# Candidate bits by four bitwise ands, a split first halving level, and 17 instead of 21 warm-up matmuls

## The diff under test

The bits are no longer normalized and subtracted in turn: each is the and of the number with 8, 4, 2 or 1, and any value but zero counts as set in a predicated copy. The scratch tile `rest` goes. The first level of the first half is done in two parts of four candidates, by ScalarE's copy and by VectorE's predicated copy alike; each level waits for its own bit. Four of the 21 warm-up matmuls are left out.

```diff
-    WARM_UP = 21
+    WARM_UP = 17
...
+        PARTS = [2, 1]
+        CHOSEN_BY = [BITS + PARTS[0] - 1, 2 * BITS + sum(PARTS) - 2]
...
             def odd_blocks(half):
-                act.wait_ge(mix_chosen, (half + 1) * BITS)
+                act.wait_ge(mix_chosen, CHOSEN_BY[half])
...
             for half in range(2):
-                nc.scalar.copy(left[half], choices[:, 0:n, :].unsqueeze(2).to_broadcast([P, n, HG, C]))\
-                  .then_inc(left_copied, 1)
+                for part in range(PARTS[half]):
+                    s = slice(part * n // PARTS[half], (part + 1) * n // PARTS[half])
+                    nc.scalar.copy(left[half][:, s, :, :],
+                                   choices[:, s, :].unsqueeze(2).to_broadcast([P, s.stop - s.start, HG, C]))\
+                      .then_inc(left_copied, 1)
...
             def split_itok():
-                value = itok[:]
                 for i in range(BITS):
-                    weight = CANDIDATES >> (i + 1)
-                    if i > 0:
-                        dve.wait_ge(bits_ready, 2 * i)
-                    nc.vector.tensor_scalar(bit[:, i, :], value, weight, None, ALU.is_ge)\
+                    nc.vector.tensor_scalar(bit[:, i, :], itok[:], CANDIDATES >> (i + 1), None, ALU.bitwise_and)\
                       .then_inc(bits_ready, 1)
-                    if i < BITS - 1:
-                        dve.wait_ge(bits_ready, 2 * i + 1)
-                        nc.vector.scalar_tensor_tensor(out=rest[:, i, :], in0=bit[:, i, :],
-                                                       scalar=-float(weight), in1=value,
-                                                       op0=ALU.mult, op1=ALU.add)\
-                          .then_inc(bits_ready, 1)
-                        value = rest[:, i, :]
...
             def pick_mix(half):
                 groups = slice(half * HG, (half + 1) * HG)
-                for level in range(BITS):
+                done = CHOSEN_BY[half - 1] if half else 0
+                n = CANDIDATES // 2
+                for part in range(PARTS[half]):
+                    s = slice(part * n // PARTS[half], (part + 1) * n // PARTS[half])
+                    dve.wait_ge(left_copied, part + 1 if half == 0 else sum(PARTS))
+                    dve.wait_ge(choices_in[1], 16)
+                    dve.wait_ge(bits_ready, 1)
+                    count = s.stop - s.start
+                    nc.vector.copy_predicated(
+                        left[half][:, s, :, :],
+                        bit[:, 0, groups].unsqueeze(1).unsqueeze(3).to_broadcast([P, count, HG, C]),
+                        choices[:, n + s.start:n + s.stop, :].unsqueeze(2).to_broadcast([P, count, HG, C]))\
+                      .then_inc(mix_chosen, 1)
+                    done += 1
+                for level in range(1, BITS):
                     n = CANDIDATES >> (level + 1)
...
+                    dve.wait_ge(mix_chosen, done)
+                    dve.wait_ge(bits_ready, level + 1)
...
             split_itok()
-            dve.wait_ge(bits_ready, 2 * BITS - 1)
             dve.wait_ge(diag_zeroed, 1)
```

More of the change, by code:

```diff
@@ L90, in adaln_ffn @@
         bit = sb("bit", [P, BITS, GROUPS], I32)
-        rest = sb("rest", [P, BITS, GROUPS], I32)
         at = 0
@@ L1080, in pick_mix @@
             def pick_mix(half):
                 groups = slice(half * HG, (half + 1) * HG)
-                for level in range(BITS):
-                    n = CANDIDATES >> (level + 1)
[L1085 to L1091, removed]
+                done = CHOSEN_BY[half - 1] if half else 0
@@ L1094, in pick_mix @@
                         bit[:, level, groups].unsqueeze(1).unsqueeze(3).to_broadcast([P, n, HG, C]),
-                        upper).then_inc(mix_chosen, 1)
-                dve.wait_ge(mix_chosen, (half + 1) * BITS)
+                        left[half][:, n:2 * n, :, :]).then_inc(mix_chosen, 1)
+                    done += 1
+                dve.wait_ge(mix_chosen, CHOSEN_BY[half])
                 for b in range(0, PER_GROUP, 2):
```

## The program it belongs to

```python
W = weights[condition]                       # weights 16 x 32 x 32, condition: 32 numbers of 0..15
y = einsum('bct,bcd->bdt', x, W)             # x 32 x 32 x 512
def rebuilt(w, base):
    d = w - base
    return base + mean(abs(d)) * sign(d)     # w1, w3: 1792 x 512, w2: 512 x 1792
gate, up = y' @ W1.T, y' @ W3.T              # y' is y as 2 x 256 x 512
out = x + (silu(gate) * up) @ W2.T           # all f32
```

## The kernel as it stood

| | before |
|---|---|
| median of three | 242.44 us |
| profiled execution's own time | 241.96 us |
| its span | 240.2 us |
| PE busy | 236.3 us (98%) |
| DVE busy | 177.5 us (74%) |
| ACT busy | 135.7 us (57%) |
| chain that ended last | PE 98%, DVE 1% |
| of it, warm-up L360 and y matmuls L366 | 3% each |
| granted TensorE clock in every slice | full |
| DMA over the first 28 us, from 4 us on | some 380 to 410 GB/s |

### One profiled run, no edit

One profiled execution on the slowest core, in us unless ns is written; L12 is line 12 of the kernel. 1 busy time (PEld: TensorE's weight loads), 2 busy tenths in 40 slices (PEclk: granted clock), 3 DMA queues, 4 the chain that ended last, 5 costly groups with the idle time before them and its releaser, 6 DMA issues.

```text
span 240.2 us, 2927 instructions
## 1 busy us (share of the span) xinstructions
PE 236.3 (98%) x1092; PEld 197.9 (82%) x1092; DVE 177.5 (74%) x215; ACT 135.7 (57%) x188; POOL 1.2 (0%) x5
## 2 busy tenths in 40 slices
PE   8999999999999999999999999999999999999995
PEld 8998888888887888888888888888888888888884
DVE  4998979996989689799999995796863452523054
ACT  5499988796999879985475641631413131322000
POOL 1000000000000000000000000000000000000000
PEclk9999999999999999999999999999999999999999
DMA  6999901586278946735622202020320760000045
GB/s 192 410 411 408 367 5 20 175 294 215 58 275 316 360 166 205 220 99 228 203 69 83 89 3 87 12 76 0 87 90 0 191 245 3 0 0 0 0 158 194
DMA packets 12510, 36.11 MB, mean 150 GB/s; under 512 B 1360, under 2 KB 2384, under 8 KB 12496
## 3 DMA queue, kind: packets, MB, share of 16 engines
q1 hardware_dynamic: 12352, 35.92, 43.3%
q10 hardware_dynamic: 144, 0.00, 0.0%
HBM read 33.82 MB, written 2.10 MB: 150 GB/s over the span
## 4 chain that ended last, share of the span: by engine, by line
PE 98%; DVE 1%; issue 0%; DVEq 0%
PE psum L471 15%; PE psum L473 15%; PE psum L475 15%; PE psum L567 10%; PE psum L566 10%; PE psum L568 10%; PE psum L366 3%; PE psum L360 3%; PE psum L431 2%; PE psum L432 2%; PE psum L408 2%; PE psum L409 2%; PE psum L394 2%; PE psum L392 2%; PE psum L453 2%; PE psum L451 2%
## 5 line engine op out<-in xcount | busy, mean ns | idle before, releaser
L567 PE MATMUL psum<-w_low,y_high 128*128 128x512 f32 (+1 forms) x114 | 43.9, 385 | 0.0
L568 PE MATMUL psum<-w_high,y_low 128*128 128x512 f32 (+1 forms) x114 | 43.9, 385 | 0.0
L566 PE MATMUL psum<-w_high,y_high 128*128 128x512 f32 (+1 forms) x114 | 43.9, 385 | 0.0
L1060 DVE TENSOR_TENSOR y_low<-hidden,y_high 128x1024 fp32r<-128x1024 f32 x14 | 17.0, 1223 | 25.5 <-ACT y_high L769 25.3
L769 ACT CAST y_high<-hidden 128x1024 fp32r<-128x1024 f32 x14 | 14.7, 1055 | 35.0 <-PE psum L568 35.0
L471 PE MATMUL psum<-y_high,w_high 128*128 128x512 f32 x88 | 34.4, 391 | 0.0
L473 PE MATMUL psum<-y_low,w_high 128*128 128x512 f32 x88 | 34.3, 389 | 0.0
L475 PE MATMUL psum<-y_high,w_low 128*128 128x512 f32 x88 | 34.2, 389 | 0.0
L471 PE MATMUL psum<-y_high,plain_w_high 128*128 128x512 f32 x66 | 25.8, 391 | 0.0
L473 PE MATMUL psum<-y_low,plain_w_high 128*128 128x512 f32 x66 | 25.7, 389 | 0.0
L475 PE MATMUL psum<-y_high,plain_w_low 128*128 128x512 f32 x66 | 25.7, 389 | 0.0
(11 more groups left out here) (110 smaller groups left out, 407.9 us busy)
## 6 DMA issues: line engine op xcount, KB each, us to landing
ring<-in_m SPq DMA_DIRECT2D x34, 512.0 KB, 4.7
ring<-in_w SPq DMA_DIRECT2D x9, 512.0 KB, 3.8
hidden<-in_w SPq DMA_DIRECT2D x6, 512.0 KB, 12.6
scratch<-in_w SPq DMA_DIRECT2D x5, 512.0 KB, 4.4
hidden<-in_x SPq DMA_DIRECT2D x4, 512.0 KB, 5.3
scratch<-in_x SPq DMA_DIRECT2D x1, 2048.0 KB, 10.0
out<-scratch SPq DMA_DIRECT2D x7, 256.0 KB, 2.6
hidden<-in_cond_w SPq DMA_DIRECT2D x2, 128.0 KB, 2.2
```

The source lines that it names most:

```text
L566: nc.tensor.matmul(dst, h_high, w_high[:, w_set, m], start=start, stop=False, skip_group_check=part)
L567: nc.tensor.matmul(dst, h_high, w_low[:, w_set, m], start=False, stop=False, skip_group_check=part)
L568: return nc.tensor.matmul(dst, h_low, w_high[:, w_set, m], start=False, stop=stop, skip_group_check=part)
L1060: nc.vector.tensor_tensor(h_part(y_low, u), hidden_of(u).rearrange("p (h t) -> p h t", h=2), h_part(y_high, u).bitcast(F32), ALU.subtract)\
```

## Timing with the edit

Run time stayed within half a per cent, down by 0.24%.

The changed kernel took 241.66 us (median of 20 executions, 241.29 to 242.64) beside 242.43 (20, 241.90 to 242.89). The ratio is 0.9976 with a 95% interval of 0.9969 to 0.9984, so the gain is 0.0024 x 242.43 = 0.6 us (0.4 to 0.75). The medians themselves are 0.77 us apart. The time lies inside the range given; the size forecast, 0.8, was somewhat too large. By the ratio the change falls within 0.3%, which had been held the less likely outcome (0.38, against 0.56 for more).

What follows compares the result with a forecast made beforehand. TensorE, waiting for nothing from its first warm-up matmul to its last, was taken to set the end; y matmuls starting 0.8 us sooner, all kept, gave 242.44 - 0.8 = 241.6 us, 8 times in 10 between 241.1 and 242.2.

Steps and rivals of the forecast that it cites:

- The four ands and the first halving level in two parts: Bit chain before the y matmuls: predicated copies start about 3.7 instead of 4.61 us, 0.9 sooner, some 0.1 given back.
- Without the shorter warm-up nothing would be gained: TensorE's queue before y: uncut warm-up ends at 8.22 us, so no gain; with the cut about 0.8, at most 0.9.
- The warm-up was forecast to end at 7.29: TensorE before y: four fewer matmuls, eight passes at 0.116 us, take 0.93 us off the end at 8.22.
- move along: After the matrices: VectorE and ScalarE, fed by the same chain, shift earlier too, so 0.8 us is kept.
- over a microsecond before its subtraction: First stage: arrival of w1 does not move, but by bytes moved its last chunk is there near 27 us.
- even unshifted the sum would leave TensorE waiting only 0.1: At the mean: last absolute sum still ending at 30.20 us, TensorE reaching the mean at 30.15 waits only 0.1.
- The fear that the pause before y would cost TensorE its rate: Pause of some 0.2 us before y: some 20 passes at 0.11 more cost 2.3 us, giving about 243.9; slower: 0.06.

## Review

### Why the prediction was right in direction and too large in size

The main cause of the outcome: the diagonal matrices for the y matmuls were placed 0.94 us sooner (7.28 instead of 8.22 us), but only 0.6 us of it reached the end, because two things limit it. In the profiled execution the warm-up matmuls ahead of the y matmuls in TensorE's queue held y until 7.76 instead of 8.32; 0.6 us was then kept to the end of the span (239.6 against 240.2). In another execution, where the warm-up had ended at 6.83, y began at 7.47, but later TensorE had to wait 0.5 us for VectorE's sum of |w1 - mean_w1|, and the span was 240.0. The kernel took 241.66 us instead of 242.43, by the ratio 0.9976 (0.9969 to 0.9984) a gain of 0.6 us (0.4 to 0.75).

The forecast was 0.8 us, and 241.6. That the median came within 0.1 of it is in part luck: the medians are 0.77 us apart in that set of executions, but 0.2 (241.88 against 242.08, ratio 0.9981, 0.9966 to 0.9997) when the same two kernels were measured again, and two steps on the way were wrong.

- **The four ands and the first halving level in two parts were forecast to save 0.9 us less 0.1: right, and a little cautious.** The predicated copies began at 3.65 instead of 4.61, and the matrices were placed at 7.28, where 7.4 had been forecast: 0.94 us sooner, with hardly anything given back for the extra instruction. The four ands do most of it: with the first level in one part again, the matrices were placed at 7.65.
- **Without the shorter warm-up nothing would be gained: right in the trace, not shown by the times.** With 21 warm-up matmuls put back alone the trace shows y at 8.69, 1.4 us after the matrices, and a span of 240.5. But the median was 241.74 us, ratio 0.9990 (0.9979 to 1.0001), and that is told apart neither from the kernel before nor from the changed one. The reverse, 17 warm-up matmuls in the kernel before, gained nothing (ratio 1.0006, 0.9998 to 1.0015). In the traces each part alone leaves the other limit standing.
- **The warm-up was forecast to end at 7.29: the step that failed in the profiled execution.** Eight passes (each warm-up matmul is two) at 0.116 us were taken off the old end, 8.22, as if TensorE's rate doubled at the same moment in every execution. It had doubled between 5 and 6 us in the trace before; in that of the changed kernel it doubled near 7, and the warm-up ended at 7.93. In a second trace of the same kernel it doubled between 4 and 5, and the warm-up ended at 6.83. The Trainium skill's page "TensorE: Matmul & The Clock Gate", section "What's actually happening", says that the activity monitor's window is free-running and so the transition point varies, by ±500 ns. That it varies is what the traces show, but by more: from about 4.7 to 6.9 us in seven traces, an estimate from how long their 26 to 42 passes took. Why it falls where it does, no run here shows.
- **VectorE and ScalarE "move along", and w1 is there "over a microsecond before its subtraction": wrong.** They won 0.14 us, not 0.8, since ScalarE's first weight copy waited 0.5 us for mean_w1. And w1 was not there near 27 us: its last piece but one landed at 28.5 in the trace before, just as its subtraction began, at 28.4 in the first trace of the changed kernel and at 28.92 in the second. So there was next to no room for VectorE to move in. The error was to take the bytes moved for the moment of landing; the landing times stood in the trace.
- **The fallback "even unshifted the sum would leave TensorE waiting only 0.1": mis-sized.** It held for the sum ending at 30.20, but the sum can come later: at 30.61 in the second trace of the changed kernel, where TensorE waited 0.5 us. With 13 warm-up matmuls y began at 7.42 and the sum ended at 30.14, so the mean of |w1 - mean_w1| ran on TensorE from 30.19, and the next block began at 33.30, against 33.33 for the changed kernel. Of 0.34 us of earlier start, 0.03 was left. So an early y was worth 0.7 us in the traces (239.5 against 240.2 in span); the shortest untraced executions, 239.3 in span, leave 0.8 or 0.9 open.
- **The fear that the pause before y would cost TensorE its rate (2.3 us; 20 passes at 0.11 are 2.2): not in the traces of this change.** y ran at 0.115 us per pass after pauses of 0.3 to 0.7 us. With 9 warm-up matmuls and 2.1 us of pause the kernel took 243.08 us, ratio 1.0042 (1.0017 to 1.0066). Too short a warm-up does lose time, then; whether by a rate lost in the pause or by one not yet risen is not shown.

What stays open: how the executions of the changed kernel divide between the two limits (each was seen in one trace), why two of its 32 executions had a span of 240.8, longer than in the trace of either limit, and why 17 warm-up matmuls in the kernel before did not narrow its spread. A doubling later than the end of the 17 could explain both; no such execution was traced.

### What to carry to other kernels

Warm-up work in an engine's queue is in front of the real work, and how long it takes depends on when the rate doubles, which one trace doesn't tell; size it by its slowest end seen and its shortest safe length (here 13 gave 241.36 us with a spread of 0.4 in only five executions, 17 a spread of 1.4 in 20 and again in 12, and 9 was 1 us slower than the kernel before). When a stage moves earlier, list everything that does not move, with its landing time as the trace has it and not as the bytes suggest, and read the slack at the first place where the two meet: the gain is capped by it.

### What the runs showed of the hardware that was not expected

- The moment at which TensorE's pass rate doubles (from 0.23 to 0.115 us for a pass of 128 columns) fell between 4 and 5 us in one trace and near 7 us in another of the same kernel, after the same uninterrupted warm-up from 1.05 us on. The column of the granted clock read 1.00 all along, so a full granted clock in the profile did not mean the full pass rate.
- Four independent ands on 128x8 integers took 0.39 us together, while the seven dependent operations of the old chain went one per 0.2 us (0.17 busy each).
- The same w1 transfer of 128 KB, queued behind the others, landed 13.2 us after its issue (15.16) in one trace of the changed kernel, at 28.4, and 14.0 us after it (14.91) in another, at 28.92.
- The mean on TensorE, when it had to be waited for, also delayed the matmul behind it: that one followed after 0.24 us instead of 0.14.
